# Two-layer block with routed experts: the sorted tiles of gate and second matrix in four runs (39, 39, 32, 32) in place of two (71, 71)

**Trace summary.** How to read it: one execution, slowest core, us unless ns; L and a number is a source line. 1 busy time by engine, 2 the same in 40 slices (tenths; PEclk the granted TensorE clock), 3 DMA queues, 4 the chain that set the end, 5 groups by cost and what they waited for, 6 DMA issues and landing times.

```text
span 1376.6 us, 18588 instructions
## 1 busy us (share of the span) xinstructions
PE 1255.6 (91%) x5412; PEld 817.5 (59%) x5412; DVE 590.1 (43%) x1541; ACT 467.2 (34%) x827; POOL 452.3 (33%) x451
## 2 busy tenths in 40 slices
PE   4999999997999999999999689887788789999992
PEld 2445558885544444444444355554687688888882
DVE  6455334568467621112121365555465562112323
ACT  2343332331322222222222465542555532223322
POOL 2000011111222222222222555532577634444440
PEclk9999999998999999999999899998899999999997
DMA  6222264343644466674545899988999944475545
GB/s 217 92 92 91 119 269 178 153 152 110 220 172 170 159 239 212 244 271 180 183 173 187 293 382 380 397 320 324 401 378 362 369 152 135 154 267 174 183 153 198
DMA packets 93009, 306.48 MB, mean 223 GB/s; under 512 B 13536, under 2 KB 26720, under 8 KB 85760
## 3 DMA queue, kind: packets, MB, share of 16 engines
q0 software_dynamic: 38880, 132.28, 27.9%
q1 hardware_dynamic: 27680, 93.02, 18.0%
q10 hardware_dynamic: 26368, 80.12, 15.0%
HBM read 179.68 MB, written 125.70 MB: 222 GB/s over the span
## 4 chain that ended last, share of the span: by engine, by line
PE 68%; DMA 14%; DVE 7%; POOL 4%; issue 3%; ACT 3%; SPq 1%; ACTq 0%; DVEq 0%; POOLq 0%
PE bank L1126 41%; DMA arena<-sorted,pos_up 7%; PE bank L1101 5%; DMA arena<-in_w_down 4%; PE bank L947 4%; PE bank L941 3%; POOL arena L642 3%; PE bank L1013 3%; PE bank L1002 2%; PE bank L999 2%; PE bank L969 2%; DVE arena L1749 1%; DMA x_sb<-in_x 1%; ACT arena L847 1%; DVE arena L1759 1%
## 5 line engine op out<-in xcount | busy, mean ns | idle before, releaser
L1126 PE MATMUL bank<-arena 128*128 x2272 | 785.0, 492 | 1.4 <-ACT arena L808 0.6
L1126 PEld LDWEIGHTS bank<-arena 128*128 128x128 f32 x2272 | 419.0, 193 | 227.6 <-issue 201.0
L631 POOL DMA_INDIRECT arena<-x_d,ids x142 | 139.3, 981 | 350.7 <-PE bank L1101 316.2
L1690 DVE COPY arena<-bank 128x512 f32<-128x512 f32 x136 | 94.0, 691 | 287.1 <-PE bank L1126 269.5
L829 ACT ACTIVATE arena<-bank 128x512 f32<-128x512 f32 x142 | 84.5, 595 | 333.4 <-PE bank L1126 333.4
L1101 PEld LDWEIGHTS bank<-ident,arena 128*128 128x128 f32 x852 | 106.8, 147 | 71.8 <-issue 65.6
L1101 PE MATMUL bank<-ident,arena 128*128 128x128 f32 x852 | 131.6, 278 | 12.7 <-issue 7.4
L648 POOL DMA_INDIRECT y_d<-arena,slots x71 | 77.0, 1084 | 141.8 <-ACT arena L823 139.1
L808 ACT ACTIVATE arena<-bank 128x256 f32<-128x256 f32 (+1 forms) x213 | 96.7, 454 | 67.9 <-PE bank L1101 66.2
L1790 DVE COPY arena<-bank 128x512 f32<-128x512 f32 x63 | 43.6, 692 | 157.5 <-PE bank L1101 156.8
L625 POOL DMA_INDIRECT arena<-inter_d,ids x71 | 69.9, 984 | 56.2 <-DVE slots L1641 35.2
(11 more groups left out here) (225 smaller groups left out, 1183.1 us busy)
## 6 DMA issues: line engine op xcount, KB each, us to landing
sorted<-arena ACTq DMA_DIRECT2D x142, 512.0 KB, 2.7
inter_d<-arena SPq DMA_DIRECT2D x32, 512.0 KB, 6.3
gate_d<-arena SPq DMA_DIRECT2D x8, 1024.0 KB, 3.9
v_d<-arena SPq DMA_DIRECT2D x8, 1024.0 KB, 3.9
arena<-gate_d SPq DMA_DIRECT2D x8, 1024.0 KB, 4.9
arena<-v_d SPq DMA_DIRECT2D x8, 1024.0 KB, 6.9
arena<-in_w_gate SPq DMA_DIRECT2D x8, 1024.0 KB, 7.3
arena<-in_w_up SPq DMA_DIRECT2D x8, 1024.0 KB, 5.9
```

What stands on the lines that cost most here:

```text
L631: pool.indirect_dma_start(rows_in[b], None, x2_d[0:known, :], indexed(ids[r][:, s:s + 1]))\
L1126: ins = pe.matmul(bank[4 + 2 * (g % 2) + h][:, 0:w], rows_t[g % 2][:, k * P:(k + 1) * P], w_sb[:, ds(e * SLAB + (k * width + h * w), w)], ...
L1690: dve.tensor_copy(y_s[g % Y_SLOTS][:, 512:1024], bank[5 + 2 * (g % 2)][:, :])\
```

**Starting point.**

- device time, median of 3: 1370.44 us
- device time of the profiled execution: 1378.74 us
- its span in the profile: 1376.6 us
- TensorE busy: 1255.6 us, 91% of the span
- VectorE, ScalarE, GpSimd busy: 590.1, 467.2, 452.3 us
- moved by DMA: 306.48 MB, mean 223 GB/s
- mean granted TensorE clock: 0.972

**Task.**

```python
def _moe_linear(x, router_w, expert_w):
    logits = x @ router_w.T
    vals, idx = jax.lax.top_k(logits, K)          # K = 2
    probs = jax.nn.softmax(vals, axis=-1)
    onehot = jax.nn.one_hot(idx, n_exp, dtype=x.dtype)
    combine = jnp.einsum('tk,tke->te', probs, onehot)
    out = jnp.zeros((x.shape[0], expert_w.shape[1]), x.dtype)
    for e in range(n_exp):
        out = out + combine[:, e:e + 1] * (x @ expert_w[e].T)
    return out
...
x = x + _L0_attn_ref(_layernorm(x), ...)
xt = _layernorm(x)
g = _moe_linear(xt, router_gate, w_gate)           # 256 -> 1024
u = _moe_linear(xt, router_up, w_up)               # 256 -> 1024
inter = jax.nn.silu(g) * u
x = x + _moe_linear(inter, router_down, w_down)    # 1024 -> 256
```

**Change tried.** The two first maps run in four runs: gate tiles 0 to 38, up tiles 0 to 38, gate tiles 39 to 70, up tiles 39 to 70, and then the 71 down tiles. After the second run the first half's inner tiles can start, so they are spread over global tiles 83 to 124 (of 142), one in every 2.75. The gate and up weights are loaded twice, so there are 40 loads of 1 MB in place of 24; the first four up slabs go to a part of the arena that the inner tiles use later. The routings of gate's half B, up and the first half of down are cut into pieces, one beside each tile, the last of them beside tiles 125 to 136. The stores of the inner tiles move from SyncE's queue to ScalarE's. Half of the last inner gathers (the gate rows of the second half's first two tiles) is issued earlier. VectorE now copies half of every up tile's product; before, ScalarE copied the last six alone.

```diff
+RUNS = [(GATE, 0, FIRST), (UP, 0, FIRST), (GATE, FIRST, NT), (UP, FIRST, NT), (DOWN, 0, NT)]
+ORDER = [(r, s, n) for n, (r, lo, hi) in enumerate(RUNS) for s in range(lo, hi)]
+AT = {(r, s): g for g, (r, s, n) in enumerate(ORDER)}
+ALL = len(ORDER)
+DOWN.base = AT[DOWN, 0]
...
+HELD = 4
+SPARE_SLAB = 12
...
-INNER_UP = {42 + 3 * t // 2: t for t in range(HT)}
+INNER_A = {83 + 11 * t // 4: t for t in range(HT)}
+ROUTED_FROM = {GATE_B: 6, UP_A: 18, UP_B: 30, DOWN_A: max(INNER_A) + 1}
...
+            def load_slab(slab, e, w):
+                sp.dma_start(w_sb_all[:, slab * SLAB:(slab + 1) * SLAB], w[:, e * SLAB:(e + 1) * SLAB])\
+                    .then_inc(w_landed.sem, 16)
+
+            for e in range(HELD):
+                load_slab(SPARE_SLAB + e, e, w_up)
+                expert_landed(landed)
+                landed += 1
+            sp.wait_ge(y_mm.sem, AT[UP, 0])
+            for e in range(HELD, E):
+                load_slab(e, e, w_up)
+                expert_landed(landed)
+                landed += 1
+            for e in range(HELD):
+                load_slab(e, e, w_gate)
+                expert_landed(landed)
+                landed += 1
+            sp.wait_ge(y_mm.sem, AT[GATE, FIRST])
+            for e in range(HELD, E):
+                load_slab(e, e, w_gate)
+                expert_landed(landed)
+                landed += 1
...
-            load_as_freed(1, w_up, GATE)
-
-            def store_inter(t):
-                sp.wait_ge(c_done.sem, t + 1)
-                sp.dma_start(inter_d[t * P:(t + 1) * P, :], inter[t % 2]).then_inc(c_stored[t % 2].sem, 16)
-
-            for t in range(HT):
-                store_inter(t)
+            load_as_freed(3, w_up, GATE)
             sp.wait_ge(routed.sem, UP_B.n + 1)
-            load_as_freed(2, w_down, UP)
-            for t in range(HT, T):
-                store_inter(t)
+            load_as_freed(4, w_down, UP)
...
+                if g == max(INNER_A) + 2:
+                    products_stored(AT[UP, FIRST] - 1)
+                    for t in range(2):
+                        gather_products(HT + t, range(2))
...
             products_stored(DOWN.base - 1)
             for t in range(2):
-                gather_products(HT + t)
+                gather_products(HT + t, range(2, 4))
...
             def inner_turned(t, first):
+                act.wait_ge(c_done.sem, t + 1)
+                act.dma_start(inter_d[t * P:(t + 1) * P, :], inter[t % 2]).then_inc(c_stored[t % 2].sem, 16)
                 act.wait_ge(c_t_mm.sem, t + 1)
...
-                r, s = place(g)
+                r, s, run = ORDER[g]
                 e = pe.value_load(expert_of[r][0:1, s:s + 1], min_val=0, max_val=E - 1)
-                pe.wait_ge(w_ready.sem, w_ready.after(e + r.column * E))
+                pe.wait_ge(w_ready.sem, w_ready.after(e + run * E))
+                slab = e if run != 1 else (e + SPARE_SLAB - (e >> 2) * SPARE_SLAB).with_bounds(min_val=HELD, max_val=SPARE_SLAB + HELD - 1)
...
+                for k, first in ROUTED_FROM.items():
+                    if g == first + 1:
+                        ranks(k, 3, 0)
+                    if g == first + 6:
+                        open_table(k, 1, 0)
+                    if g in range(first + 7, first + 7 + BATCHES):
+                        add_to_table(k, g - first - 7, 1, 0)
```

More of the change, by code:

```diff
@@ L65, in __init__ @@
     def __init__(self, n, matrix):
-        self.n, self.matrix, self.column, self.base = n, matrix, n, n * NT
+        self.n, self.matrix, self.column = n, matrix, n
 GATE, UP, DOWN = ROUTES = [Route(n, m) for n, m in enumerate(("gate", "up", "down"))]
-ALL = len(ROUTES) * NT
+RUNS = [(GATE, 0, FIRST), (UP, 0, FIRST), (GATE, FIRST, NT), (UP, FIRST, NT), (DOWN, 0, NT)]
[3 more added lines that the diff above has]
+DOWN.base = AT[DOWN, 0]
 class Routing:
@@ L91 @@
 CHUNKS = 4
+HELD = 4
+SPARE_SLAB = 12
 OUT_SLOTS = 4
 Y_SLOTS = 3
-INNER_UP = {42 + 3 * t // 2: t for t in range(HT)}
+INNER_A = {83 + 11 * t // 4: t for t in range(HT)}
+ROUTED_FROM = {GATE_B: 6, UP_A: 18, UP_B: 30, DOWN_A: max(INNER_A) + 1}
 INNER_DOWN = {1 + t: HT + t for t in range(HT)}
 OUT_AT = {46 + t: t for t in range(HT)}
-WHOLE_UP, WHOLE_DOWN = range(65, NT), range(18, 26)
+WHOLE_DOWN = range(18, 26)
 def halved(g):
-    r, slot = ROUTES[g // NT], g % NT
-    return slot not in (WHOLE_DOWN if r is DOWN else WHOLE_UP if r is UP else ())
+    return g - DOWN.base not in WHOLE_DOWN
 def halves(g):
@@ L305, in block_kernel @@
         w_sb = cut(E * SLAB)
+        w_sb_all = arena[:, :]
         ring = cut(4 * INNER)
@@ L311, in block_kernel @@
         y_down = [y_s[b % 2][:, b // 2 * D:(b // 2 + 1) * D] for b in range(OUT_SLOTS)]
-        assert used[0] <= still_used_from
+        assert used[0] <= still_used_from and used[0] == SPARE_SLAB * SLAB
         in8 = cut(8 * INNER)
@@ L405, in place @@
         def place(g):
-            return ROUTES[g // NT], g % NT
+            return ORDER[g][:2]
         AHEAD = 3
@@ L490, in _ @@
                 expert_landed(e)
+            sp.wait_ge(lg_ready.sem, lg_ready.after(M - 1))
+            sp.wait_ge(x2_stored.sem, x2_stored.landed(M - 1))
+            landed = E
+            def load_slab(slab, e, w):
[19 more added lines that the diff above has]
+                landed += 1
             def load_as_freed(n, w, before):
                 with sp.Fori(0, E) as e:
-                    products = sp.value_load(run_counts[before][0:1, ds(e, 1)], min_val=before.base + 1,
-                                             max_val=before.base + NT)
+                    products = sp.value_load(run_counts[before][0:1, ds(e, 1)], min_val=AT[before, FIRST] + 1,
+                                             max_val=AT[before, NT - 1] + 1)
                     sp.wait_ge(y_mm.sem, products)
@@ L632, in gather_rows, with gather_products @@
                         .then_inc(rows_got[b].sem, 16)
-            def gather_products(t):
-                if t >= 2:
+            def gather_products(t, ks=range(4)):
+                if t >= 2 and ks[0] == 0:
                     pool.wait_ge(c_done.sem, t - 2 + 1)
-                known = {GATE: NT * P, UP: (FIRST if t < HT else NT) * P}
-                for k in range(4):
+                known = (FIRST if t < HT else NT) * P
+                for k in ks:
                     r = (GATE, UP)[k // 2]
                     at = pos[r.matrix][:, t, k % 2:k % 2 + 1]
-                    pool.indirect_dma_start(in4[t % 2][k], None, sorted_d[r][0:known[r], :],
+                    pool.indirect_dma_start(in4[t % 2][k], None, sorted_d[r][0:known, :],
                                             indexed(at)).then_inc(c_got[t % 2].sem, 16)
@@ L661, in _, with rows_known @@
             pool.wait_ge(routed.sem, GATE_A.n + 1)
[L662 to L676, removed]
+            def rows_known(g):
+                if g == AT[GATE, SURE]:
+                    pool.wait_ge(x2_stored.sem, x2_stored.landed(M - 1))
+                    pool.wait_ge(routed.sem, GATE_B.n + 1)
+                if g == AT[UP, 0]:
+                    pool.wait_ge(routed.sem, UP_A.n + 1)
+                if g == AT[UP, SURE]:
+                    pool.wait_ge(routed.sem, UP_B.n + 1)
+            for g in range(AHEAD):
+                gather_rows(g)
+            for g in range(DOWN.base):
+                if g + AHEAD < DOWN.base:
+                    rows_known(g + AHEAD)
+                    gather_rows(g + AHEAD)
+                if g == AT[GATE, FIRST] + 1:
+                    products_stored(AT[GATE, FIRST] - 1)
                     for t in range(2):
                         gather_products(t)
-                if s in INNER_UP and INNER_UP[s] + 2 < HT:
-                    gather_products(INNER_UP[s] + 2)
+                if g in INNER_A and INNER_A[g] + 2 < HT:
+                    gather_products(INNER_A[g] + 2)
+                if g == max(INNER_A) + 2:
+                    products_stored(AT[UP, FIRST] - 1)
+                    for t in range(2):
+                        gather_products(HT + t, range(2))
             pool.wait_ge(routed.sem, DOWN_A.n + 1)
@@ L875, in _ @@
                 r, s = place(g)
-                if g + 1 < ALL and g + 1 != DOWN.base:
+                if g + 1 < ALL:
                     turned(g + 1)
@@ L880, in _ @@
                     x2_root(M - 1)
[L881 to L884, removed]
+                if g in INNER_A:
+                    inner_turned(INNER_A[g], 1)
+                if g + 1 in INNER_A:
+                    if g + 1 == min(INNER_A):
                         act.wait_ge(weights_made.sem, weights_made.after(0))
-                    inner(INNER_UP[s + 1])
+                    inner(INNER_A[g + 1])
                 if r is DOWN and s in INNER_DOWN:
@@ L899, in _ @@
                     stored(g)
-                    turned(g + 1)
-                if r is GATE and s == 1:
+                if g == 1:
                     x2_turned(M - 2, (1, 3))
```

(108 more changed lines are left out.)

**After the run.** New time over old: 1.0147, so slower.

The changed kernel takes 1392.95 us (median of 4 runs, 1385.13 to 1396.09), the kernel before 1372.16 us beside it: ratio 1.0147, 95% interval 1.0116 to 1.0178. It is slower by 1.5%, where the forecast was 1340 us and a gain. The profiled execution took 1395.64 us, its span is 1393.9 us.

What follows compares the result with a forecast made beforehand. It took DMA, not TensorE, to bound the kernel where the change acts. 647 plus 216 plus about 40 gave 903; 25 more, 928; about 155 more, 1083 instead of 1112: 29 us less, hence 1340 us, range 1314 to 1362.

Steps and rivals of the forecast that it cites:

- tile 83 at 647 us: Gate and up tiles: global tile 83, 30 tiles of 3.66 us ahead of the first inner tile at 757, comes at about 647 us.
- the 59 tiles from there at 216 us: From global tile 83 to the down tiles: 59 gate and up tiles at 3.66 us each take 216 us.
- the inner tiles' own work on TensorE at 40: Same stretch: sixteen inner tiles add about 40 us of TensorE, 124.9 us less 23 tiles of 3.66.
- The added 25 us: Same stretch: added because DMA has work for longer, 226 us instead of about 197, moving the down start from 903 to 928.
- the three terms: From tile 83 to the first down tile: 216 us of tiles, about 40 of inner tiles, 25 added for DMA.
- strongest way to be slower: Inner stretch: row gathers queue behind product gathers, nothing overlaps, down starts at 1011, about 1424 us; slower in all 0.06.
- first reason: Ahead of the down tiles: eight slab loads, 918 to 983 us, and an inner store until 991 leave the path.
- the forecast of 155 us for that stage: Down tiles beside sixteen inner tiles: 9.4 us each, with start-up about 155 us, ending at 1083 instead of 1112.
- The rest of the down tiles is unchanged: Down tiles after the inner tiles beside them: no change in time claimed.

**Why the prediction was wrong.**

**The main cause.** The change made the kernel 1.5% slower (1392.95 us against 1372.16) because TensorE waits for the gathered rows of the gate and up tiles. These row gathers stand in GpSimd's order behind four gathers of 512 KB of products for each inner tile (eight ahead of the first), and GpSimd issues them only three tiles ahead. From 600 to 1150 us these waits are 37.6 us; before the change there were none. With the rows issued seven tiles ahead in eight buffers and nothing else altered, the changed kernel takes 1353.34 us: the waits are gone, and the kernel is 1.5% faster than before. With the product gathers only split, two beside one tile and two beside the next, it takes 1368.04 us. The longer lead in the kernel before gains nothing (1374.38 us).

**Why this didn't show before.** The lead is counted in tiles and not in time. With an inner tile at every 1.5 tiles, TensorE itself waited for inner tiles, each cost 9.2 us (14 in 129 us), and three tiles lasted about 18 us (three tiles are two inner tiles). With an inner tile at every 2.75, three tiles last 11 us of products (3 times 3.66) and one inner tile's work on TensorE, about 2.8 us (1.08 of transposes and 1.69 of router products). A row gather that GpSimd issues 5 us late, behind four product gathers at 1.25 us each, and that lands in 6.9 us, the median, is still in time; one that takes up to 15.0 us is not. GpSimd adds to this by standing still ahead of product gathers until an inner tile's buffers are free, 96.0 us in 14 waits against 37.0 before. TensorE waited for rows seven times, 17.4 us the first time.

**The step that failed.** The prediction put tile 83 at 647 us, the 59 tiles from there at 216 us, the inner tiles' own work on TensorE at 40, and added 25 us for transfers, so that the down tiles would start at 928 us. The first down tile was multiplied at 977.6 us. The added 25 us were the mis-sized term: they were worked out from bytes and a rate (82 MB at 363 GB/s, 226 us against about 197, which is 29), as if the transfers came in any order that TensorE could use, and rows that come late were put at nothing. The rate was not what failed: with seven tiles of lead and the same bytes, the first down tile came at 933.4 us, and the 59 tiles from tile 83 (653.4 us) took 280.0 us, where the three terms add up to 281. That the sum fits there does not show each term right. What the late rows cost on top was 44.2 us (977.6 less 933.4). Between tile 81 and the last up tile TensorE idled 44.1 us, 37.6 of them for rows, against 11.7 us with the longer lead, and the same 1033 matmul instructions took 281.9 us against 270.4, at a mean granted clock of 0.93 against 0.98. TensorE stood from 650.0 to 667.4 us for the first late rows, and from 654 to 671 us its clock was at the lower level (0.50).

**The rival that was too cheap.** The prediction named the mechanism, row gathers queued behind product gathers, as its strongest way to be slower. It priced it as a case in which nothing overlaps, with the down tiles 83 us later (1011 us) and a time of 1424 us, and gave every slower outcome together a chance of 0.06. The mechanism came at about half of that price: 44.2 of 83 us. The trace of before shows no wait for row gathers, but that says nothing of the lead in a new order: there another wait, for the inner tiles, ended later.

**Terms that were a little off.** Tile 83 was counted back from 757 us as the start of the first inner tile of before. That was the edge of a window: the tile with the first inner tile started at 765.6 us, and tile 83 of before at 656.0. In the changed kernel tile 83 started at 673.4 us, behind the first late rows, and at 653.4 with the longer lead, 6 us after the forecast. The same window, 757 to 905 us, holds the first 14 inner tiles and not 16 (the tile with the 16th started at 914.1 us), so that the 40 us for the inner tiles' own work are low: 16 times 2.8 us is 44 to 45.

**The second loads.** Sixteen more megabyte loads were counted as part of the 25 us. Left out, they give 17.7 us while the lead is short, nearly all of it as shorter waits for row gathers (37.6 to 20.8 us), and 6.5 us with the longer lead. They make the late gathers later: behind the same eight product gathers, the first row gather landed in 13.48 us with these loads and in 8.50 without. Either cure, the longer lead or the missing loads, brings the kernel at least level with before, so the loss needs both; the longer lead does it with every load in place.

**The down slabs and the store.** The prediction's first reason was that the eight down slabs, loaded one after another, and the store of an inner tile behind them would leave the path. They were moved, but from the first to the 18th down tile, beside which the second half's inner tiles stand, the kernel takes 153.5 us where it took 154.2; the forecast of 155 us for that stage was right because it put no gain there. The part behind the last up tile got back 13.4 us, and 12.7 of them lie ahead of the first down tile: before, TensorE made the last routing tables of the down tiles there and GpSimd waited 26.5 us for them, until 950.4 us; now, cut into pieces, they are ready before the last up tile starts. No run undid this alone.

**What was right.** The rest of the down tiles is unchanged, as forecast: 235.0 us from the 18th to the last, before and after.

**Not the spreading.** With the inner tiles as dense as before, in the new order, the kernel takes 1389.37 us, 3.6 us less, within the spread of the runs. Fewer waits for rows (23.4 us, 17.0 of them the first) are then paid for with a stretch in which the DMA engines are full: 144 us for 21 tiles and 14 inner tiles, against 129 before the change.

**Still open.** With the longer lead the three tiles from 81 to 84, beside which the first inner tile stands, still take 26.1 us in place of the 11 of undisturbed tiles. TensorE waits there 9.4 us for an inner tile whose gathers start only when the last product of up tiles 0 to 38 is stored; no run took this apart. How much of the late rows is GpSimd's standing still and how much its issuing was not separated either, and no run put the inner stores back on SyncE's queue or VectorE's extra copies back on ScalarE.

**What to carry to other kernels.**

A prefetch depth counted in tiles shrinks in time when the tiles get faster; price it in microseconds, as issue delay plus landing time behind everything that shares its order, not as bytes over a rate. When one engine issues both small urgent gathers and large patient ones in one order, put the small ones further ahead, or break up the large ones, before the stage is made faster. That a trace shows no wait for a transfer does not show that the transfer has time to spare: another wait may only end later.

**What the runs showed of the hardware.**

A gather of 128 KB issued by GpSimd landed in 3.2 us (median, from 520 to 630 us) with no product gathers about, in 6.9 us (median) in the inner stretch, and in 13.5 and 15.0 us right behind eight and four gathers of 512 KB, with weight loads on other queues beside them; without the second weight loads it was 8.5 us behind the eight. GpSimd issues such gathers 1.25 us apart (0.94 busy, 0.30 idle), those of 128 KB and of 512 KB alike. The 16 DMA engines gave 417 GB/s over 50 us with gathers, loads and stores mixed, where the fullest slice of the kernel before shows 401.
